# Joining the two heads of a pair in one PSUM bank and in 512-column operations

## The diff under test

K (and Q) of both heads of a pair go to the two halves of one PSUM bank, and the banks alternate between pairs; so do those of V. The BW buffers are arranged so that the two heads' equal halves are adjacent: BW0 with BW1, and BW2 with BW3. Operations that need no constant of a head are issued once over 512 columns; the others stay as they were. Events are kept by pair (g) in place of by head. `BW0` to `BW3` begin at columns 0, 256, 512 and 768.

```diff
                     for p in range(4):
+                        g = t * 4 + p
+                        pkb = PB0 if p % 2 == 0 else PB1
+                        pvb = PB2 if p % 2 == 0 else PB3
                         for h in (2 * p, 2 * p + 1):
-                            pk = PB0 if h % 2 == 0 else PB1
-                            pv = PB2 if h % 2 == 0 else PB3
-                            g2 = t * 8 + h - 2
-                            wt = [fcast]
-                            if g2 >= 0:
-                                wt += [f_er[g2], f_pr[g2]]
+                            hoff = (h % 2) * 256
+                            wt = [fcast] + ([f_er[g - 2]] if g >= 2 else [])
...
+                                waits=([f_pr[g - 2]] if (g >= 2 and dc == 0 and h % 2 == 0) else []))
                         fmm = pr.fence("tensor")
+                        wsc = [fmm, w_bias] + ([f_pr[g - 1]] if g >= 1 else [])
...
-                            f_er[t * 8 + h] = pr.fence("scalar")
+                        f_er[g] = pr.fence("scalar")
...
-                            pr.op("vector", lambda e, B=Ba, B2=Bb: e.tensor_tensor(
-                                bwc(B), bwc(B), bwc(B2), ALU.add))
-                            pr.op("vector", lambda e, pv=pv, B=Ba, B2=Bb:
-                                  e.tensor_tensor(bwc(B2), bwc(B), pv[:, 0:256],
-                                                  ALU.mult))
+                        pr.op("vector", lambda e: e.tensor_tensor(
+                            BW[:, BW0:BW0 + 512], BW[:, BW0:BW0 + 512],
+                            BW[:, BW2:BW2 + 512], ALU.add))
+                        pr.op("vector", lambda e, pvb=pvb: e.tensor_tensor(
+                            BW[:, BW2:BW2 + 512], BW[:, BW0:BW0 + 512],
+                            pvb[:, 0:512], ALU.mult))
...
-                            f_pr[t * 8 + h] = pr.fence("vector")
+                        f_pr[g] = pr.fence("vector")
...
-                            pr.op("scalar", lambda e, B=Ba, B2=Bb: e.activation(
-                                bwc(B2), bwc(B), AF.Exp))
+                        pr.op("scalar", lambda e: e.activation(
+                            BW[:, BW2:BW2 + 512], BW[:, BW0:BW0 + 512], AF.Exp))
                         fs_e = pr.fence("scalar")
+                        pr.op("vector", lambda e: e.tensor_scalar(
+                            BW[:, BW2:BW2 + 512], BW[:, BW2:BW2 + 512], 1.0,
+                            None, ALU.min), waits=[fs_e])
+                        pr.op("vector", lambda e: e.tensor_scalar(
+                            BW[:, BW0:BW0 + 512], BW[:, BW0:BW0 + 512], 0.0,
+                            None, ALU.max))
+                        pr.op("vector", lambda e: e.tensor_tensor(
+                            BW[:, BW0:BW0 + 512], BW[:, BW2:BW2 + 512],
+                            BW[:, BW0:BW0 + 512], ALU.add))
...
+                        pr.op("scalar", lambda e: e.activation(
+                            BW[:, BW2:BW2 + 512], BW[:, BW2:BW2 + 512], AF.Ln),
+                            waits=[fv_c])
+                        pr.op("scalar", lambda e: e.activation(
+                            BW[:, BW2:BW2 + 512], BW[:, BW2:BW2 + 512], AF.Exp,
+                            scale=-1.0))
                         fs_z = pr.fence("scalar")
+                        wv2 = [fs_z] + ([f_wo[g - 1]] if g >= 1 else [])
+                        pr.op("vector", lambda e: e.tensor_tensor(
+                            HB[:, 0:512], BW[:, BW0:BW0 + 512],
+                            BW[:, BW2:BW2 + 512], ALU.mult), waits=wv2)
+                        f_att[g] = pr.fence("vector")
```

More of the change, by code:

```diff
@@ L413, in build_nc @@
                     for p in range(4):
+                        g = t * 4 + p
+                        pkb = PB0 if p % 2 == 0 else PB1
+                        pvb = PB2 if p % 2 == 0 else PB3
+                        first = (t == 0)
                         for h in (2 * p, 2 * p + 1):
-                            pk = PB0 if h % 2 == 0 else PB1
-                            pv = PB2 if h % 2 == 0 else PB3
-                            g2 = t * 8 + h - 2
-                            wt = [fcast]
-                            if g2 >= 0:
-                                wt += [f_er[g2], f_pr[g2]]
+                            hoff = (h % 2) * 256
+                            wt = [fcast] + ([f_er[g - 2]] if g >= 2 else [])
                             for dc in range(DC):
-                                pr.op("tensor", lambda e, pk=pk, R=Ra, dc=dc, h=h:
-                                      e.matmul(pk[:, 0:256], wk_t(R, dc, h), xtc(dc),
+                                pr.op("tensor", lambda e, pkb=pkb, hoff=hoff,
+                                      R=Ra, dc=dc, h=h:
+                                      e.matmul(pkb[:, hoff:hoff + 256],
+                                               wk_t(R, dc, h), xtc(dc),
                                                start=(dc == 0), stop=(dc == DC - 1)),
@@ L426, in build_nc @@
                             for dc in range(DC):
-                                pr.op("tensor", lambda e, pv=pv, R=Ra, dc=dc, h=h:
-                                      e.matmul(pv[:, 0:256], wv_t(R, dc, h), xtc(dc),
-                                               start=(dc == 0), stop=(dc == DC - 1)))
+                                pr.op("tensor", lambda e, pvb=pvb, hoff=hoff,
+                                      R=Ra, dc=dc, h=h:
+                                      e.matmul(pvb[:, hoff:hoff + 256],
+                                               wv_t(R, dc, h), xtc(dc),
+                                               start=(dc == 0), stop=(dc == DC - 1)),
+                                      waits=([f_pr[g - 2]] if (g >= 2 and dc == 0 and h % 2 == 0) else []))
@@ L430, in build_nc @@
                         fmm = pr.fence("tensor")
+                        wsc = [fmm, w_bias] + ([f_pr[g - 1]] if g >= 1 else [])
                         for h in (2 * p, 2 * p + 1):
[L432 to L442, removed]
-                            f_er[t * 8 + h] = pr.fence("scalar")
-                        for h in (2 * p, 2 * p + 1):
[L445 to L449, removed]
+                            hoff = (h % 2) * 256
@@ new lines, in build_nc @@
+                            Ba = BW0 if h % 2 == 0 else BW1
+                            Bb = BW2 if h % 2 == 0 else BW3
+                            pr.op("scalar", lambda e, pkb=pkb, hoff=hoff, h=h,
+                                  B=Ba: e.activation(
+                                      bwc(B), pkb[:, hoff:hoff + 256], AF.Exp,
+                                      bias=bcolv(B_BK + h), scale=1.0),
+                                  waits=wsc if h % 2 == 0 else ())
+                            pr.op("scalar", lambda e, pkb=pkb, hoff=hoff, h=h,
+                                  B=Bb: e.activation(
+                                      bwc(B), pkb[:, hoff:hoff + 256], AF.Relu,
+                                      bias=bcolv(B_BK + h), scale=1.0,
+                                      accum_out=ccol(C_T0 if h % 2 == 0 else C_T1)))
@@ L450, in build_nc @@
+                        f_er[g] = pr.fence("scalar")
+                        for h in (2 * p, 2 * p + 1):
+                            Ba = BW0 if h % 2 == 0 else BW1
                             pr.op("vector", lambda e, h=h, B=Ba, first=first:
@@ L454, in build_nc @@
                                                   accum_out=ccol(C_SUME + h)),
-                                  waits=[f_er[t * 8 + h]])
+                                  waits=[f_er[g]] if h % 2 == 0 else ())
+                            ct = C_T0 if h % 2 == 0 else C_T1
                             pr.op("vector", lambda e, h=h, ct=ct, first=first:
@@ L504, in build_nc @@
                     for p in range(4):
+                        g = t * 4 + p
+                        pqb = PB0 if p % 2 == 0 else PB1
                         for h in (2 * p, 2 * p + 1):
-                            pq = PB0 if h % 2 == 0 else PB1
-                            g2 = t * 8 + h - 2
-                            wt = [fcast] + ([f_aev[g2]] if g2 >= 0 else
+                            hoff = (h % 2) * 256
+                            wt = [fcast] + ([f_aev[g - 2]] if g >= 2 else
                                             [pr.fence("scalar")])
                             for dc in range(DC):
-                                pr.op("tensor", lambda e, pq=pq, R=Ra, dc=dc, h=h:
-                                      e.matmul(pq[:, 0:256], wq_t(R, dc, h),
+                                pr.op("tensor", lambda e, pqb=pqb, hoff=hoff,
+                                      R=Ra, dc=dc, h=h:
+                                      e.matmul(pqb[:, hoff:hoff + 256],
+                                               wq_t(R, dc, h),
                                                xtc(dc), start=(dc == 0),
@@ L516, in build_nc @@
```

(24 more changed lines are left out.)

## What the kernel has to compute

```python
Q  = elu(einsum('nsd,hdk->nshk', x, Wq[i]) + bq[i]) + 1
Kf = elu(einsum('nsd,hdk->nshk', x, Wk[i]) + bk[i]) + 1
V  = einsum('nsd,hdk->nshk', x, Wv[i]) + bv[i]
KV, sumK = sum(Kf * V, axis=1), sum(Kf, axis=1)
att = Q * KV[:, None] * (1.0 / (Q * sumK[:, None] + 1e-06))
y = gelu(att.reshape(n, s, H * K) @ Wo[i] + bo[i])
x = layer_norm(y + residual)
```

## The kernel as it stood

| | us |
|---|---|
| time, median of 2 runs | 19141.44 (18829.33 to 19453.55) |
| profiled execution, its own time | 19053.91 |
| its span, slowest core | 19052.4 |
| TensorE matmuls busy | 8988.7 (47%) |
| ScalarE busy | 5850.3 (31%) |
| VectorE busy | 4668.9 (25%) |

### Profiler output for the unedited kernel

How to read it: one execution, slowest core, us unless ns; L and a number is a source line. 1 busy time by engine, 2 the same in 40 slices (tenths; PEclk the granted TensorE clock), 3 DMA queues, 4 the chain that set the end, 5 groups by cost and what they waited for, 6 DMA issues and landing times. The chain is left out here.

```text
span 19052.4 us, 183560 instructions; the slowest of 8 cores (18645.7 to 19052.4 us)
## 1 busy us (share of the span) xinstructions
PE 8988.7 (47%) x57698; PEld 6197.9 (33%) x57698; DVE 4668.9 (25%) x12946; ACT 5850.3 (31%) x12309; POOL 49.3 (0%) x86
## 2 busy tenths in 40 slices
PE   2436543574347433753365436643574346244434
PEld 1214431452135322532154214431453135112212
DVE  2331133113221232123311331133213321320023
ACT  2233323332333233323333233323332333311131
POOL 0000000000000000000000000000000000000000
PEclk9657765786568666876577657765786568565556
DMA  5101140106010511051012101030003000019940
GB/s 54 9 0 10 12 34 0 9 1 44 2 9 1 36 9 9 1 36 9 0 10 31 15 0 10 9 37 0 9 1 45 0 9 1 23 28 168 169 74 18
DMA packets 24478, 449.18 MB, mean 24 GB/s; under 512 B 4448, under 2 KB 5600, under 8 KB 8672
## 3 DMA queue, kind: packets, MB, share of 16 engines
q0 software_dynamic: 15904, 406.85, 19.2%
q1 hardware_dynamic: 7616, 30.59, 0.5%
HBM read 835.90 MB, written 8.39 MB: 44 GB/s over the span
## 5 line engine op out<-in xcount | busy, mean ns | idle before, releaser
L129 PE MATMUL pb<-xt,wreg 128*128 128x256 bf16 x28672 | 4714.0, 329 | 3016.4 <-ACT xt L344 1629.6
L129 PE MATMUL pb<-hb,wreg 128*128 128x256 bf16 x20480 | 3237.8, 315 | 3368.0 <-DVE hb L568 2937.4
L129 PEld LDWEIGHTS pb<-xt,wreg 128*128 128x128 bf16 x28672 | 3300.1, 117 | 4117.8 <-issue 3248.5
L129 PEld LDWEIGHTS pb<-hb,wreg 128*128 128x128 bf16 x20480 | 2276.6, 112 | 4018.3 <-issue 3482.8
L656 ACT ACTIVATE hb<-pb,biasb 128x256 bf16<-128x256 f32 x2048 | 971.5, 474 | 2969.4 <-PE pb L129 2963.4
L129 PE MATMUL pb<-hb,identb_sb 128*1 128x512 bf16 (+1 forms) x1496 | 651.1, 478 | 1974.0 <-DVE hb L302 1024.5
L702 DVE TENSOR_TENSOR stream<-stream,bw 128x256 f32<-128x256 f32 x512 | 217.9, 426 | 3102.2 <-ACT bw L697 3092.5
L331 ACT ACTIVATE stream<-bw,biasb 128x256 f32<-128x256 f32 x1024 | 613.9, 599 | 1087.4 <-DVE bw L325 1087.4
L436 ACT ACTIVATE bw<-pb,biasb 128x256 f32<-128x256 f32 x512 | 242.5, 474 | 2288.1 <-PE pb L129 1844.0
L129 PEld LDWEIGHTS pb<-hb,identb_sb 128*1 128x1 bf16 (+1 forms) x1496 | 119.5, 89 | 2465.2 <-issue 2456.1
L537 DVE TENSOR_SCALAR bw<-bw 128x256 f32<-128x256 f32 x512 | 150.6, 294 | 2209.1 <-ACT bw L531 2180.8
(11 more groups left out here) (137 smaller groups left out, 6909.9 us busy)
## 6 DMA issues: line engine op xcount, KB each, us to landing
wreg<-wblob POOLq DMA_DIRECT2D x48, 4096.0 KB, 80.9
eh<-fblob POOLq DMA_DIRECT2D x32, 6144.0 KB, 42.7
bw<-ximg SPq DMA_DIRECT2D x16, 512.0 KB, 3.6
se<-fblob POOLq DMA_DIRECT2D x2, 2048.0 KB, 12.7
bw<-bdimg SPq DMA_DIRECT2D x16, 256.0 KB, 30.3
biasb<-bblob SPq DMA_DIRECT2D x8, 64.0 KB, 62.6
fbias<-fblob SPq DMA_DIRECT2D x16, 32.0 KB, 22.1
bw<-identb SPq DMA_DIRECT2D x1, 144.0 KB, 2.6
```

Of the source, the lines that this page charges most:

```text
L129: return self._e.matmul(*a, **k)
```

## Expected

The prediction took both touched stages to be bound by engines taking turns, not by any one engine's work. It summed 480 us (K/V) and 380 us (Q/output) to 860 us saved, predicting 18,260 us, range 17,900 to 18,600.

## On the chip

New time over old: 0.9601, so faster.

| | before | after |
|---|---|---|
| time, us, median | 18991.88 (10 runs) | 18207.77 (11 runs) |
| profiled execution, its own time, us | 19053.91 | 18170.16 |
| its span, slowest core, us | 19052.4 | 18168.4 |
| instructions | 183560 | 177704 |

The ratio is 0.9601, with a 95% interval of 0.956 to 0.9643: 784 us less by the medians. The forecast was 18,260 us within 17,900 to 18,600.

A forecast was written before the change was run, and what follows sets the result against it.

The forecast's parts named there:

- matmuls leave the period: K/V stage: with alternating PSUM banks matmuls run beside ScalarE and VectorE; period 7.8 us, three pairs of four gain 2.5, 480 us.
- ScalarE and VectorE keep taking turns: K/V stage: the two still alternate, since the next activations wait for the previous products; two hand-overs in a 7.8 us period.
- the engines stay in series and each joined operation saves its fixed part: Q/output stage, 15.18 us a pair: engines still take turns; merged operations save 1.5 us x 256 pairs = 380 us.
- The way to a smaller gain: Both stages: doubled VectorE cost and unhidden lower-clock matmuls leave some 250 us, 18,890 us; chance of within 2%: 0.08.

## Afterwards

### Why the prediction was right

The time moved as forecast, by 784 us where 860 had been summed, and the measured 18,208 us lies in the range. That it is only 52 us from the forecast 18,260 is in part luck: the forecast started from a median of two runs, 19,141 us, which came out at 18,992 with ten, so that a start 150 us too high and a gain 76 us too large pulled in opposite directions (and 19,141 less 860 is 18,281, not 18,260). The main cause of the gain is shown: the K/V stage and the Q/output stage became shorter by 56.0 and 42.0 us in each of 8 sublayers, 448 + 336 = 784 us, the first because its matmuls left the period of a pair, the second because joined operations are shorter than two single ones.

- **K/V stage, matmuls leave the period: right.** Alternating the PSUM banks lets TensorE work on the next pair while ScalarE and VectorE work on this one. The period was forecast at 7.8 us and is 7.76 on average behind the first tile of a sublayer (10.16 before). With the banks and the events by pair, the operations cut back to 256 columns, it is 8.28, and 355 of the 448 us remain. With the joined operations and the events by pair but a single bank it is 12.92, worse than before the change, and the kernel takes 19,320 to 19,389 us.
- **ScalarE and VectorE keep taking turns: right.** The trace names VectorE's last operation as the releaser of the first activation of a tile's second and later pairs (5.35 us idle before it), where it named TensorE before (7.93).
- **Q/output stage, the engines stay in series and each joined operation saves its fixed part: right.** From the first activation of a pair to its first output matmul, 1.5 us were forecast and 1.41 to 1.46 saved (9.57 to 8.15 in the second pair of a tile). With all of this stage's operations cut back to 256 columns, it took 796.1 us a sublayer again, as the 796.7 before the change.
- **The sum 76 us too large: two terms mis-sized.** The K/V stage was put at 480 us and gave 448: 2.5 us a pair was read from one pair of 10.29 us, where the mean over all tiles was 10.15 before and 7.72 after, so that the pairs inside a tile gave 466; the first pair of each tile, taken as unchanged, became 0.24 us longer, and the step into the next stage 0.66. The Q/output stage was put at 380 and gave 336. Its chain gave about 369; but TensorE's part between the first output matmul and the next pair's activations, taken as unchanged, grew by 0.48 us in the first pair of a tile and 0.33 in the second (5.58 to 5.92), which is 0.77 us over a tile with the third pair's -0.05, or 43 us over the 56 tiles behind the first of each sublayer. The first tiles gave some 12 back.
- **Why that part grew.** In the second pair, the same 32 matmuls run at a clock that falls to half (granted 0.50) while TensorE waits 8 us or more for the other engines, and rises again while they run. Before the change, 76% of these pairs took 5.45 to 5.7 us for it, the clock rising some 3.5 us behind the first output matmul. After it there were two levels: in 44% of the pairs the clock rose 2.6 to 3.3 us behind it and the part took 5.29 us on average, in 56% it rose 4.8 us behind it or later and the part took 6.41. With 48 or 68 extra matmuls a pair put into the idle time, the part fell to 3.86 us in the 31% of the second pairs in which the granted clock stayed at 1.00, and the stage to 733.3 us: the clock is what sets it. Why the shorter wait moved the rise to two places stays open. In the first pair, 0.36 of the 0.48 us lie in its 32 matmuls too, half of them at a mean granted clock of 0.52 in place of 0.59; no experiment took it apart. The Trainium skill, page "TensorE: Matmul & The Clock Gate", section "What's actually happening", states that the array's default is 1.2 GHz, that activity releases it to 2.4 GHz, and that the place of the step varies with where the first matmul lands in a window that runs by itself. These traces agree on the two levels and on a place that varies; what sets the place, no run here shows. Whether the longer first pair of the K/V tiles has the same reason is not shown.
- **The way to a smaller gain didn't come.** It was that 512-column VectorE operations cost twice the short ones and that the matmuls, at the lower clock throughout, don't hide. They cost 692 ns against 426 (650 had been estimated), and 32 matmuls took 5.32 us at a granted clock of 0.68, within a period of 7.7. At the lower clock throughout they would take some 7 us, an estimate from 16 matmuls that took 3.57 us at 0.50, and by it they would still just fit.

### What to carry to other kernels

Look first at what releases the engine that opens the period. Where it is the matmuls, held back by a PSUM bank whose reader comes last, a second bank takes them out of the period, and joining operations alone can lose, since with one event for two heads the matmuls wait for both heads' products, where they used to start behind the first head's (12.92 us against 10.16). Where engines work strictly in series, a second bank by itself gained nothing here and shorter links did: joining two 256-column operations saved 0.16 us each time on VectorE and 0.2 on ScalarE, before the gaps between instructions. And a shorter wait of TensorE isn't all gain: price the matmuls behind it at the granted clock that the trace shows there, and look at many pairs, not one: the pair first read here, at 6.36 us, was one of two levels.

### What was not expected of the hardware

- In the kernel with 48 or 68 unused matmuls a pair in the Q/output stage, sixteen 128x128x256 matmuls took 1.91 us after 0.90 us of idle time and 3.41 after 2.40, in the same tile: idle time far below the 8 us of this stage can already cost the clock. It need not: in 141 of 448 second pairs of a tile the clock stayed at 1.00 over 2.52 to 3.03 us of idle time, and in the other 307 it fell with 1.64 to 3.03.
- A TENSOR_SCALAR with plain constants grew by only 133 ns from 256 to 512 columns (294 to 427), a TENSOR_TENSOR by 266 (426 to 692).
- Extra work made a stage shorter: (3 x 48 + 68) x 64 = 13,568 matmuls per core whose results nobody reads took 171 us off the eight Q/output stages.
